# Moving exponentials to ScalarE, regrouping its tables, summing left products in TensorE and copying results from SBUF to SBUF

## The diff under test

The exponential of the real parts, 15 VectorE operations before, is one ScalarE Exp at the start, with `decays` loaded earlier. The order of the jobs is q exponentials, q sines, row sines, row exponentials (it was q sines, q exponentials, row exponentials, row sines), so ScalarE loads Exp, Sin, Exp. `turn_hi` is made by VectorE. The warm-up matmuls are 16 instead of 12, wait for `head` and multiply that. The left products aren't added: both stay in `lt`, are made in two halves of the steps, and TensorE sums them, with twice the result matmuls. Each chunk of results goes from `hx` straight into `h` by four DMAs instead of one write and one read of DRAM.

```diff
-QMAG_JOB = 4
-MAG_JOB = QMAG_JOB + 2
-ROW_JOB = MAG_JOB + NCHK
-LEFT_FIRST = 3
-TURN_AT = 3
+QMAG_JOB = 0
+Q_JOB = QMAG_JOB + 2
+ROW_JOB = Q_JOB + 4
+MAG_JOB = ROW_JOB + NCHK
+LEFTS = 2
+TURN_AT = 5
-WARM = 12
+WARM = 16
...
                 sp.wait_ge(h_read, k + 1)
-                rows = h_dram[k * CS:(k + 1) * CS].rearrange("(g s) ca p -> (s ca) g p", s=S4)
-                sp.dma_start(rows, hx[:, k].rearrange("q (g p) -> q g p", p=NP)).then_inc(kept.h_out[k], 16)
-                if 2 <= k:
-                    load_h(sp, kept, h_dram, k - 2)
+                for gl in range(CG):
+                    s = k * CS + gl * S4
+                    sp.dma_start(kept.h[s:s + S4].rearrange("s c l -> s (c l)"),
+                                 hx[:, k, gl * NP:(gl + 1) * NP]).then_inc(kept.h_in, 16)
...
+            dve.wait_ge(are_ready, 1)
+            link(v.scalar_tensor_tensor(ar[:], are[:], -1.0, per_n(dt[:]), ALU.mult, ALU.mult))
+            link(v.tensor_copy(ar_hi[:], ar[:, 0:NQ]))
...
-            exponential(are[:].rearrange("q i n -> q (i n)"), decays[:].rearrange("q i n -> q (i n)"),
-                        e2[:, 0], e2[:, 1], e2[:, 2], e2i[:])
...
-            def left(k):
-                s = slice(k * CS, (k + 1) * CS)
-                dve.wait_ge(w_copied, 1)
-                tmp = lt2[:, k % 2].rearrange("q (s x) -> q s x", s=CS)
-                count(v.tensor_tensor(by_channel(lt[:, s]), per_step(1, s), per_channel(0, s), ALU.mult))
-                link(v.tensor_tensor(by_channel(tmp), per_step(0, s), per_channel(1, s), ALU.mult))
-                v.tensor_tensor(lt[:, s], lt[:, s], tmp, ALU.add).then_inc(lt_ready, 1)
-            def right(k):
-                dve.wait_ge(job_read, ROW_JOB + k + 1)
-                v.tensor_tensor(mag[:, k], row[:, k % 3], mag[:, k], ALU.mult).then_inc(row_ready, 1)
-            for k in range(NCHK):
-                if k < LEFT_FIRST:
-                    left(k)
-            for k in range(NCHK):
-                right(k)
-                if k + LEFT_FIRST < NCHK:
-                    left(k + LEFT_FIRST)
+            dve.wait_ge(w_copied, 1)
+            for part in range(LEFTS):
+                s = slice(part * SEQ // LEFTS, (part + 1) * SEQ // LEFTS)
+                for i in range(2):
+                    last = v.tensor_tensor(by_channel(lt[:, i, s]), per_step(1 - i, s), per_channel(i, s), ALU.mult)
+                last.then_inc(lt_ready, 1)
+            for k in range(NCHK):
+                dve.wait_ge(job_read, MAG_JOB + k + 1)
+                v.tensor_tensor(waves[:, k], mag[:, k % 3], waves[:, k], ALU.mult).then_inc(row_ready, 1)
...
+            act.wait_ge(in_decays, 16)
+            a(are[:], decays[:], ACT.Exp).then_inc(are_ready, 1)
...
                 for gl in range(CG):
-                    for s4 in range(S4):
-                        sl = gl * S4 + s4
-                        last = mm(res_ps[k % 2][s4 * CA:(s4 + 1) * CA, gl * NP:(gl + 1) * NP],
-                                  lt[:, k * CS + sl, :], mag[:, k, sl * NP:(sl + 1) * NP], start=True, stop=True)
+                    for i in range(2):
+                        for s4 in range(S4):
+                            sl = gl * S4 + s4
+                            last = mm(res_ps[k % 2][s4 * CA:(s4 + 1) * CA, gl * NP:(gl + 1) * NP],
+                                      lt[:, i, k * CS + sl, :], waves[:, k, sl * NP:(sl + 1) * NP],
+                                      start=(i == 0), stop=(i == 1))
...
-                    mm(turn_ps[:, 0:P], kept.ident[:], kept.ident[:], start=True, stop=True)
-            pe.wait_ge(in_ident, 16)
+                    mm(turn_ps[:, 0:P], head[:, 0:P], head[:, 0:P], start=True, stop=True)
+            pe.wait_ge(in_head, 16)
             warm(WARM)
```

More of the change, by code:

```diff
@@ L40 @@
 HEAD_COLS = NQ + 3 + 2 * NSTATE
-QMAG_JOB = 4
-MAG_JOB = QMAG_JOB + 2
-ROW_JOB = MAG_JOB + NCHK
-LEFT_FIRST = 3
-TURN_AT = 3
+QMAG_JOB = 0
[4 more added lines that the diff above has]
+TURN_AT = 5
 RESULT_FROM, COPY_FROM = 2, 3
-EARLY_LOADS = 6
-WARM = 12
+WARM = 16
 MAGIC = 12582912.0
@@ L107, in __init__, with s4d @@
         self.raw_in = [sem(f"raw_in{i}") for i in range(NRAW)]
-        self.h_out = [sem(f"h_out{k}") for k in range(NCHK)]
         self.in_const, self.h_in = sem("in_const"), sem("h_in")
-def load_h(sp, kept, h_dram, k):
-    sp.wait_ge(kept.h_out[k], 16)
-    s = slice(k * CS, (k + 1) * CS)
-    sp.dma_start(kept.h[s].rearrange("s c l -> s (c l)"), h_dram[s].rearrange("s ca p -> s (ca p)")).then_inc(kept.h_in, 16)
-def s4d(nc, ins, kept, h_dram):
+def s4d(nc, ins, kept):
     raw, lora_w = kept.raw, kept.lora_w
@@ L140, in s4d @@
         e1, e1i = sb("e1", [P, 4, NQ + 1]), sb("e1i", [P, NQ + 1], I32)
-        e2, e2i = sb("e2", [P, 3, (NQ + 1) * N]), sb("e2i", [P, (NQ + 1) * N], I32)
         are, ar = sb("are", [P, NQ + 1, N]), sb("ar", [P, NQ + 1, N])
@@ L156, in s4d @@
         qsc, qmag = sb("qsc", [P, 2, SEQ, NA]), sb("qmag", [P, SEQ, NA])
-        lt, lt2 = sb("lt", [P, SEQ, CA]), sb("lt2", [P, 2, CS * CA])
-        row, mag = sb("row", [P, 3, CE]), sb("mag", [P, NCHK, CE])
+        lt = sb("lt", [P, 2, SEQ, CA])
+        mag, waves = sb("mag", [P, 3, CE]), sb("waves", [P, NCHK, CE])
         hx = sb("hx", [P, NCHK, CG * NP])
@@ L167, in s4d @@
         dve_done, pool_done = sem("dve_done"), sem("pool_done")
-        steps_ready, turn_ready, turns_hi, turns_ready = (sem(x) for x in ("steps_ready", "turn_ready", "turns_hi", "turns_ready"))
-        rates_ready = sem("rates_ready")
+        steps_ready, turns_ready = sem("steps_ready"), sem("turns_ready")
+        are_ready, rates_ready = sem("are_ready"), sem("rates_ready")
         lw_ready = sem("lw_ready")
@@ L201, in per_step @@
         def per_step(i, s):
-            return qsc[:, i, s, :].unsqueeze(2).broadcast_to([P, CS, BPC, NA])
+            return qsc[:, i, s, :].unsqueeze(2).broadcast_to([P, SEQ // LEFTS, BPC, NA])
         def per_channel(i, s):
-            return pq[:, i, :, s].rearrange("q c s -> q s c").unsqueeze(3).broadcast_to([P, CS, BPC, NA])
+            return pq[:, i, :, s].rearrange("q c s -> q s c").unsqueeze(3).broadcast_to([P, SEQ // LEFTS, BPC, NA])
         def q_part(x, z):
@@ L216, in _ @@
             sp.dma_start(head[:], ins["head"]).then_inc(in_head, 16)
+            sp.dma_start(decays[:], ins["decays"]).then_inc(in_decays, 16)
             sp.dma_start(freqs[:], ins["freqs"]).then_inc(in_freqs, 16)
-            sp.dma_start(decays[:], ins["decays"]).then_inc(in_decays, 16)
             sp.dma_start(steps[:], ins["steps"]).then_inc(in_steps, 16)
@@ L271, in _ @@
             exponential(dt[:], log_dt, e1[:, 0], e1[:, 1], e1[:, 2], e1i[:])
+            dve.wait_ge(are_ready, 1)
+            link(v.scalar_tensor_tensor(ar[:], are[:], -1.0, per_n(dt[:]), ALU.mult, ALU.mult))
+            link(v.tensor_copy(ar_hi[:], ar[:, 0:NQ]))
+            for r in range(2):
+                last = v.scalar_tensor_tensor(rates[:, :, r], ar_hi[:].bitcast(F32), zcol, ar[:, 0:NQ], ALU.mult, ALU.add)
+            last.then_inc(rates_ready, 1)
             dve.wait_ge(in_freqs, 16)
@@ L282, in _ @@
                 last = v.scalar_tensor_tensor(turn2[:, :, r], theta[:, 0:NQ], 1.0 / (2 * math.pi), offset, ALU.mult, ALU.add)
-            last.then_inc(turn_ready, 1)
+            count(last)
             count(v.tensor_scalar(vturn, theta[:, NQ], 1.0 / (2 * math.pi), None, ALU.mult))
-            dve.wait_ge(turn_ready, 1)
-            dve.wait_ge(turns_hi, 1)
+            settle()
+            link(v.tensor_copy(turn_hi[:], turn2[:]))
             v.scalar_tensor_tensor(turns[:], turn_hi[:].bitcast(F32), zcol, turn2[:], ALU.mult, ALU.add).then_inc(turns_ready, 1)
-            settle()
             v.scalar_tensor_tensor(t[:, 2, :], vturn, -1.0, vturn, ALU.mult, ALU.max).then_inc(abs_ready, 1)
-            dve.wait_ge(in_decays, 16)
-            exponential(are[:].rearrange("q i n -> q (i n)"), decays[:].rearrange("q i n -> q (i n)"),
-                        e2[:, 0], e2[:, 1], e2[:, 2], e2i[:])
[L295 to L300, removed]
             em, lim = t[:, 3, :], t[:, 4, :]
@@ L334, in _ @@
                                    ALU.mult, ALU.subtract).then_inc(weights_ready, 1)
-            dve.wait_ge(job_read, QMAG_JOB + 2)
+            dve.wait_ge(job_read, Q_JOB + 4)
             for i in range(2):
@@ L379, in _ @@
             den, m1, m2, ur, ui = (u[:, i, :] for i in range(5))
-            pool.wait_ge(rates_ready, 1)
+            pool.wait_ge(are_ready, 1)
+            pool.wait_ge(in_freqs, 16)
             pool.wait_ge(in_b, 16)
@@ L417, in _ @@
             a(magic[:], steps[:, STEP_COLS:], ACT.Copy).then_inc(steps_ready, 1)
-            act.wait_ge(turn_ready, 1)
-            a(turn_hi[:], turn2[:], ACT.Copy).then_inc(turns_hi, 1)
+            act.wait_ge(rates_ready, 1)
+            a(t[:, 5, :], ar_s, ACT.Exp).then_inc(decay_ready, 1)
+            for n in range(QMAG_JOB, QMAG_JOB + 2):
```

(60 more changed lines are left out.)

## What the kernel has to compute

```python
def _s4d_kernel(log_dt, C, B, inv_A_real, A_imag, L):   # H=128, N=64, L=1024, C = x: (16, 128, 64, 2)
    dt = exp(log_dt)
    A = -exp(inv_A_real) + 1j * A_imag
    dtA = A * dt[:, None]
    Cc = (B * C) * (exp(dtA) - 1.0) / A
    V = exp(dtA[:, :, None] * arange(L))
    return 2.0 * einsum('chn,hnl->chl', Cc, V).real
h = _s4d(x, ...)
h = h + attention(layernorm(h), wq, wk, wv, wo)
h = h + lora_ffn(layernorm(h), W, bias, A, Bf, coeffs, scales)
```

## Where the time went without the edit

| what | before |
|---|---|
| time | 385.06 us |
| the profiled execution's own time, and its span on the slowest core | 388.97 us, 387.2 us |
| PE, DVE, ACT, POOL busy | 342.8, 261.7, 212.4, 65.8 us |
| chain that ended last | PE 80%, DVE 10%, DMA 5%, ACT 2% |
| of that, h_rows<-hx and h<-h_rows | 2% and 2% |
| one ScalarE pass over 128x1024 from a pair of banks | 1.01 to 1.04 us |
| one ScalarE table load (four of them in the first part) | 1.28 us |
| `steps` landed, first argument matmul (q sines) | 8.2 us, 13.64 us |
| q sines began and ended on ScalarE | 15.26 us, 19.38 us |
| `weights` done, first result matmul | 28.63 us, 40.23 us |
| last `hx` copied, `h` all in and statistics began | 59.5 us, 71.43 us |

### Profiler output for the unedited kernel

How to read it: one execution, slowest core, us unless ns; L and a number is a source line. 1 busy time by engine, 2 the same in 40 slices (tenths; PEclk the granted TensorE clock), 3 DMA queues, 4 the chain that set the end, 5 groups by cost and what they waited for, 6 DMA issues and landing times.

```text
span 387.2 us, 6099 instructions; the slowest of 8 cores (377.1 to 387.2 us)
## 1 busy us (share of the span) xinstructions
PE 342.8 (89%) x2340; PEld 300.3 (78%) x2340; DVE 261.7 (68%) x417; ACT 212.4 (55%) x396; POOL 65.8 (17%) x82
## 2 busy tenths in 40 slices
PE   0837890299998999999999999999999999969996
PEld 0824560288998989989989989989988987858985
DVE  5889993465577865874874883883883867996513
ACT  2768346124557763863863773772772847734410
POOL 0060000000022301301301301310410412072000
PEclk9955555589999999999999999999999999998888
DMA  7800039717264474464465365455356443843102
GB/s 175 280 8 0 15 69 146 209 54 231 96 192 135 144 200 149 121 223 146 116 209 142 133 190 154 145 176 156 130 191 167 118 156 114 243 140 110 47 2 108
DMA packets 20205, 53.62 MB, mean 138 GB/s; under 512 B 6224, under 2 KB 7632, under 8 KB 20048
## 3 DMA queue, kind: packets, MB, share of 16 engines
q1 hardware_dynamic: 20176, 53.23, 47.3%
HBM read 51.12 MB, written 2.10 MB: 137 GB/s over the span
## 4 chain that ended last, share of the span: by engine, by line
PE 80%; DVE 10%; DMA 5%; ACT 2%; issue 1%; POOL 1%; SPq 0%; DVEq 0%; POOLq 0%
PE acc L711 12%; PE acc L713 12%; PE acc L712 12%; PE proj L712 10%; PE proj L711 10%; PE proj L713 10%; PE score L806 4%; DMA h_rows<-hx 2%; PE turn L815 2%; DMA h<-h_rows 2%; DMA steps<-in_steps 2%; PE res L538 1%; DVE qsc L339 1%; PE turn L711 1%; DVE xn L1065 1%; PE turn L712 1%
## 5 line engine op out<-in xcount | busy, mean ns | idle before, releaser
L1031 DVE TENSOR_TENSOR wl<-raw,wh 128x1024 fp32r<-128x1024 f32 x90 | 110.8, 1246 | 30.2 <-ACT wh L892 29.1
L892 ACT ACTIVATE wh<-raw 128x1024 fp32r<-128x1024 f32 x92 | 95.4, 1056 | 39.0 <-PE acc L713 33.3
L711 PE MATMUL proj<-xh,wh 128*128 128x256 f32 x336 | 97.6, 291 | 0.0
L712 PE MATMUL proj<-xl,wh 128*128 128x256 f32 x336 | 95.4, 284 | 0.0
L713 PE MATMUL proj<-xh,wl 128*128 128x256 f32 x336 | 95.3, 284 | 0.0
L712 PEld LDWEIGHTS proj<-xl,wh 128*128 128x128 f32 x336 | 64.9, 193 | 0.4
L711 PEld LDWEIGHTS proj<-xh,wh 128*128 128x128 f32 x336 | 64.8, 193 | 0.4
L713 PEld LDWEIGHTS proj<-xh,wl 128*128 128x128 f32 x336 | 64.8, 193 | 0.0
L936 ACT ACTIVATE prob<-prob,stat 128x128 f32<-128x128 f32 x64 | 24.9, 391 | 54.9 <-DVE stat L1102 54.9
L674 POOL TENSOR_TENSOR rot<-rot,sin 128x256 f32<-128x256 f32 x40 | 32.5, 811 | 129.0 <-ACT rot L930 128.8
L711 PE MATMUL acc<-wh,oh 128*128 128x512 f32 x128 | 51.0, 398 | 0.0
(11 more groups left out here) (174 smaller groups left out, 487.8 us busy)
## 6 DMA issues: line engine op xcount, KB each, us to landing
raw<-in_stream SPq DMA_DIRECT2D x92, 512.0 KB, 4.1
h_rows<-hx SPq DMA_DIRECT2D x8, 128.0 KB, 3.4
h<-h_rows SPq DMA_DIRECT2D x8, 128.0 KB, 4.2
out<-h SPq DMA_DIRECT2D x3, 256.0 KB, 2.0
bias<-in_bias SPq DMA_DIRECT2D x1, 512.0 KB, 7.5
steps<-in_steps SPq DMA_DIRECT2D x1, 448.0 KB, 6.1
out<-h SPq DMA_DIRECT2D x2, 128.0 KB, 1.9
freqs<-in_freqs SPq DMA_DIRECT2D x1, 160.0 KB, 4.1
```

The costliest lines, as they stand in the source:

```text
L711: mm(out, wah, bh, start=start, stop=False)
L712: mm(out, wah, bl, start=False, stop=False)
L892: nc.scalar.activation(dst, src, ACT.Copy).then_inc(done, 1)
L1031: v.tensor_tensor(dst, src, hi.bitcast(F32), ALU.subtract).then_inc(done, 1)
```

## Expected

What follows the first part was taken as TensorE-bound and unchanged, so only the statistics' start counts: issues to 59.0 us, about 5 us of weight splitting, start near 64.2 instead of 71.43, gain about 7: 378 us, 8 in 10 within 371 to 383.5.

## Measured

The edit hardly moved the run time (-0.49%).

The changed kernel took 383.48 us (median of 11 runs, 382.86 to 383.71) beside 385.42 us before (11 runs): ratio 0.9951, 95% interval 0.9933 to 0.9969. That is a gain of 1.9 us where 7 were predicted.

A forecast was written before the change was run, and what follows sets the result against it.

The forecast's parts named there:

- Four DMA issues at 0.42 us follow: After the last chunk's copy near 57.3 us: four issues at 0.42 us each, to 59.0 us, landing about 2 us later.
- the strongest way to a loss: Each of 32 small copies holds its queue about 1 us; statistics near 76, about 390 us; chance of any slower result 0.11.
- the q sines and TensorE's clock: First part: ScalarE sets the pace, q sines until about 19.5 us, row sines and turned-weights copy to about 26.5 us.
- the first issue at 38.5 us: Start of the small copies from `hx` to `h`, named in the 390 us case: from 38.5 us on.
- the 59.0 us it forecast: End of the DMA issues after the last result chunk: 59.0 us, with landing about 2 us later.
- 64.2 was forecast: Start of the statistics in the next part: near 64.2 us instead of 71.43, a gain of about 7 us.
- The weights were ready: First part: moving the exponential off VectorE makes the weights ready some 8 us earlier, about 20.7 us.
- the left products took: Four left products, 2048 elements wide, at 2.28 us each, ending at 35.6 us.
- one chunk of results: 64 result matmuls at 0.50 of TensorE's clock: 2.02 us per chunk, 16.2 us for eight.
- The last chunk was out: End of the results: results end near 56.5 us and the last copy near 57.3 us.
- its way to 368 us: TensorE holds full clock through the results, VectorE ends them near 47 us, and the time is about 368 us.
- the split of the weight chunks: Opening of the next part: rounding and splitting the weight chunks takes about 5 us before the statistics.

## Review

### Why the prediction was too high in its gain

**The main cause.** The change made four DMAs of each chunk where there had been a write and a read, 32 in all, and SyncE needs 0.60 us for each of them. On the slowest core it issued from 45.07 to 64.26 us, 7.9 us beyond the last result chunk (56.40 us), and the next part of the kernel can't start before it has finished. The queue ended that late for two reasons together, the 19.19 us that its 32 issues took and its start some 5 us later than planned, which came from TensorE's clock (below). With the trip through DRAM put back alone, the changed kernel took 380.17 us instead of 383.48 (ratios to before 0.9843 and 0.9951). With 12 of the 32 copies issued by ScalarE it took 380.15 us. With each copy cut in two, so that 64 were issued, it took 401.13 us.

**The step that failed** is the one after the last chunk: "Four DMA issues at 0.42 us follow". The term is mis-sized, 0.60 us instead of 0.42; and it was added to the last chunk as if the queue were free by then. It was not, for 32 issues of 0.60 us that start with the first chunk are longer than the eleven or so microseconds in which all chunks come out. With 0.42 us the 32 issues would have ended near 45.07 + 32 x 0.42 = 58.5 us, or with the last chunk at 58.1, and by that estimate the gain would have been near what was forecast. The prediction did name this queue as the strongest way to a loss, at 1 us per issue; the runs showed the milder form of it, and it took most of the gain but not all.

**A second step missed: the q sines and TensorE's clock.** The prediction had ScalarE end the q sines near 19.5 us and the left products start near 26.5; on the slowest core it was 22.0 and 30.9. The new order leaves TensorE idle from 10.2 to 12.4 us, the granted clock, 1.00 up to 12 us, was 0.50 (1.2 GHz) while the q sines ran, and one q sine job took 1.88 us instead of the 1.03 us it had taken before. With nine extra matmuls in that gap the clock stayed at 1.00 (2.4 GHz), the q sines ended at 18.8 us, and the statistics started at 64.1 us instead of 69.5 with the same 19.19 us of issues; the ratio to before was 0.983. The Trainium skill says in "TensorE: Matmul & The Clock Gate", section "What's actually happening", that the throttled state is the default and activity releases it. This pair of runs agrees as far as the filled gap kept the clock up; but once it had fallen, TensorE was busy without a pause from 15 to 25 us on the slowest core and was granted 0.50 all that time, so being busy did not release it soon.

How long the half clock lasted also made some cores late. On cores 0, 2 and 7 of the changed kernel the clock was back at 1.00 by 25 us, the left products began at 27.5 and the statistics at 65.8 to 66.0; on cores 1 and 3 it was 0.58 from 25 to 30 us, the left products began at 30.9 and the statistics at 69.5.

**The two misses needed each other.** The prediction had the first issue at 38.5 us, although its own terms (results from 37 us, 2.0 us for a chunk, 0.9 us for the wait and the copy) give about 40. From either, 32 issues of 0.60 us end at 57.7 or 59.2 us, and four of them behind its last chunk (57.3 us) at 59.7: at most 0.7 us beyond the 59.0 us it forecast. It took a first chunk 5 us late to bring the end of the queue to 64.26. The kernel with the nine extra matmuls shows it: its first issue came at 39.76 us, the last ended at 58.95, the statistics started at 64.14 us where 64.2 was forecast, and its profiled execution took 378.26 us where 378 was. So either remedy gave back most of the gain: the trip through DRAM (0.9843), or the clock (0.983). Both together were not run.

**What held.** The weights were ready at 21.3 us where 20.7 was said, the left products took 2.23 us each where 2.28 was said, and one chunk of results took about 1.9 us at half the clock where 2.0 was said. The last chunk was out at 56.4 us where 57.3 was said, by luck in part: the results began 4 us late (41.0 instead of 37), and then the clock rose to 1.00 near 50 us, which the forecast had only as its way to 368 us, and a chunk took 1.1 us. After the opening of the next part the split of the weight chunks took 5 us, as said. The gain of the rest of the change, with the trip through DRAM kept, was 1.6%, about 6 us.

**What the direct copies were worth.** The statistics' wait for DRAM, 4.2 us on the slowest core before, did vanish. But it was paid for by an idle time of 11.5 us on VectorE ahead of the split of the weights, where before it had been 5.9 us. Put alone into the kernel before, the copies moved the start of the statistics on its late cores hardly at all (71.8 us at the latest, against 72.2).

### What to carry to other kernels

Count the DMA issues of a stretch and multiply by the queue's time for one: a transfer through DRAM in two issues can beat a direct one in four. When the queue is longer than the work that feeds it, the end is the first chunk plus all the issues, so fewer DMAs or an earlier first chunk help, and a faster last chunk does not. A second queue helps as long as its engine has no work in the chain: here ScalarE's own issues held up the chunks that it had to copy. A change of the order of the work should also be read for the gaps that it opens in TensorE's work.

### What the runs showed of the hardware that was not expected

An issue of a copy inside SBUF took 0.60 us whether it moved 32 KB or (0.57) 16 KB. The instruction itself lasted 0.55 us in the median, where the issue of a 128 KB write from the same SBUF tile to DRAM had lasted 0.36 to 0.43. With both queues issuing, SyncE's kept their median of 0.55 us; on ScalarE one by itself took 0.56 us at the least, two in a row 1.34 to 1.46 us. The Trainium skill, "DMA: Bandwidth & Descriptors", section "Issuing engines are not separate DMA queues", says that issuing from several engines saves only the time it takes to initiate a DMA, "which is usually small relative to the DMA itself". The first half agrees with the run on two queues, which had issued everything by 61.5 instead of 64.3 us; the second doesn't fit here, where 19.19 us of issuing were the limit while the DMA engines were busy for 0.23 to 0.31 of the time.

In some executions two neighbouring cores had a granted clock of 0.81 from about 350 us to the end: cores 0 and 1 of the kernel before, 2 and 3 of the changed kernel with two issuing queues, 6 and 7 of the kernel before with the direct copies alone. They took about 316 us from the statistics on instead of 311 to 313. Core 0 and core 2 of the same execution of the kernel before (the clock is the third number from the end):

```profile
360.00:387.00 27.00, 23.96 (x110) 20.41 (x109) 8.38 (x11) 3.90 (x5) 0.00 (x0) 0.81 0.11 39
360.00:387.00 27.00, 15.21 (x67) 12.11 (x65) 5.74 (x9) 1.57 (x2) 0.00 (x0) 0.99 0.11 39
```

In the changed kernel's 11 executions no core took more than 381.9 us, and a core that starts its statistics at 69.5 us and then needs 316 would take 385.5, so none can have had it on a late core. What brings it about stays open.
